# A selective-scan layer: du*B of six steps made by ScalarE in token layout and transposed into PSUM by TensorE; GpSimd makes eight steps instead of ten

## The edit

Six steps (MOVED: 5, 9, 13, 18, 28, 31) leave the VectorE and GpSimd lists, and GpSimd's list POOLED goes from ten to eight. So 18 steps are left to VectorE. For the moved steps, du of two channel blocks is transposed by TensorE once for each half of a chunk into token layout (128 tokens x 256 channels, four blocks), through the work banks, and copied to `du_t` by ScalarE; B is transposed likewise (`b_t`). For each moved step ScalarE multiplies each of the four token blocks by a column of `b_t` as a per-partition scale, into the single buffer `du_b`; TensorE transposes the eight 128x128 blocks back, straight into the two PSUM slots that the scans read. dA of these steps goes to SBUF as for the VectorE steps. Five pieces for the work banks are added to the table, and their numbers and banks are dealt anew. To make room, `pick` keeps one column a state and is broadcast when it is read, and half of `yg` lives in `sp_e`.

```diff
-    POOLED = (2, 5, 9, 12, 16, 18, 21, 23, 25, 28)
-    OWNED = STEPS - len(POOLED)
+    POOLED = (2, 6, 10, 15, 17, 20, 23, 25)
+    MOVED = (5, 9, 13, 18, 28, 31)
+    SCALE_AT = {5: 3, 9: 7, 13: 11, 18: 16, 28: 26, 31: 29}
+    OWNED = STEPS - len(POOLED) - len(MOVED)
+    FILLED = OWNED + 2 * len(MOVED)
     SLOTS = 4
-    USES = [(k, role) for k in range(STEPS) for role in ((0, 1) if k in POOLED else ("spread", 0, 1))]
+    USES = [(k, role) for k in range(STEPS) for role in ((0, 1) if k in POOLED or k in MOVED else ("spread", 0, 1))]
...
-    PIECES = {g: at for g, at in ([(HS0 + i, (i, 1)) for i in range(4)] + [(CONV0 + i, (4 + 2 * i, 2)) for i in range(4)]
-                                  + [(YT2, (12, 1)), (YT2 + 1, (13, 1)), (XP, (14, 2)), (OUT0, (16, 2)), (OUT1, (18, 1))]
-                                  + [(DT0 + i, (19 + i, 1)) for i in range(4)] + [(YT0, (22, 1)), (YT0 + 1, (23, 1))]
+    PIECES = {g: at for g, at in ([(DU[0][0], (0, 1)), (HS[0], (0, 1)), (DU[0][1], (1, 1))] + [(HS[i], (i, 1)) for i in (1, 2, 3)]
+                                  + [(CONV0 + i, (4 + 2 * i, 2)) for i in range(4)] + [(YT2, (12, 1)), (YT2 + 1, (13, 1))]
+                                  + [(DU[1][0], (13, 1)), (DU[1][1], (14, 1)), (XP, (14, 2)), (OUT0, (16, 2)), (OUT1, (18, 1))]
+                                  + [(DT0 + i, (19 + i, 1)) for i in range(4)] + [(YT0, (22, 1)), (YT0 + 1, (23, 1)), (BT, (24, 1))]
...
+        du_t, du_b, b_t = m.sb("du_t", [P, TB, 2 * P]), m.sb("du_b", [P, TB, 2 * P]), m.sb("b_t", [P, 2, TB, NS])
...
+            def du_by_tokens(c, p, q, i):
+                pe.wait_ge(s_du, c * IB + (2 + 2 * q))
+                for tb in (2 * i, 2 * i + 1):
+                    for j in range(2):
+                        at = (tb % 2) * 2 * P + j * P
+                        mm = nc.tensor.transpose(p_w[:, BANK[DU[q][i]], at:at + P], du[:, p, 2 * q + j, tb * P:(tb + 1) * P], ident_sb[:, :])
+                mm.then_inc(s_wk, 1)
...
+            def bu_from_tokens(c, p, k, j):
+                if k not in MOVED:
+                    return
+                pe.wait_ge(s_a, c * len(MOVED) + (MOVED.index(k) + 3))
+                wait_slot(pe, c, k, j)
+                for tb in range(TB):
+                    mm = nc.tensor.transpose(p_q[:, slot(p, k, j), tb * P:(tb + 1) * P], du_b[:, tb, j * P:(j + 1) * P], ident_sb[:, :])
+                mm.then_inc(s_bb, 1)
...
                     if k + SPREAD_AHEAD < STEPS:
                         spread(c, p, k + SPREAD_AHEAD)
+                        bu_from_tokens(c, p, k + SPREAD_AHEAD, 0)
...
                     for at, g, i, n in issue_order(first, last):
                         if at == k:
                             piece(c, 1 - p, nhalf, g, i, n, first, last)
+                    if k + SPREAD_AHEAD < STEPS:
+                        bu_from_tokens(c, p, k + SPREAD_AHEAD, 1)
...
+            def empty_du(c, q, i):
+                act.wait_ge(s_wk, count(c, DU[q][i]) + 1)
+                nc.scalar.copy(du_t[:, 2 * i:2 * i + 2, :], p_w[:, BANK[DU[q][i]], :].rearrange("p (t n) -> p t n", t=2)).then_inc(s_wkf, 1)
+
+            def scale_du(c, p, k):
+                i, n = MOVED.index(k), k % NS
+                act.wait_ge(s_wkf, count(c, DU[k // NS][1]) + 1)
+                if i == 0:
+                    at_least(act, s_bb, filled(c + -1, MOVED[-1]) + 2)
+                else:
+                    act.wait_ge(s_bb, filled(c, MOVED[i - 1]) + 2)
+                for tb in range(TB):
+                    op = nc.scalar.activation(du_b[:, tb, :], du_t[:, tb, :], ACT.Copy, scale=b_t[:, p, tb, n:n + 1])
+                op.then_inc(s_a, 1)
...
+                    for moved in MOVED:
+                        if SCALE_AT[moved] == k:
+                            scale_du(c, p, moved)
                     if k + AHEAD < STEPS:
                         decay(c, p, k + AHEAD)
...
             def times_b(c, p, k):
-                if k in POOLED:
+                if k in POOLED or k in MOVED:
                     return
...
                 for j in range(2):
-                    dve.wait_ge(s_bu, c * (2 * OWNED) + (i * 2 + j + 1))
-                    dve.wait_ge(s_da, c * (2 * OWNED) + (i * 2 + j + 1))
+                    if k in MOVED:
+                        dve.wait_ge(s_bb, filled(c, k) + (j + 1))
+                    else:
+                        dve.wait_ge(s_bu, c * (2 * OWNED) + (owned(0, k) * 2 + j + 1))
+                    dve.wait_ge(s_da, c * (2 * in_sbuf(STEPS)) + (i * 2 + j + 1))
```

More of the change, by code:

```diff
@@ L769, in mamba @@
     TB = T // P
-    HS0, CONV0, YT2, XP, OUT0, OUT1, DT0, YT0, GATE0, G = 0, 4, 8, 10, 11, 12, 13, 17, 19, 23
-    BANK = [0, 1, 0, 1, 0, 1, 0, 1, 0, 1, 0, 1, 1, 1, 0, 1, 0, 1, 0, 1, 0, 1, 0]
-    OLD, OWN = (YT2, YT2 + 1, OUT0, OUT1), (YT0, YT0 + 1)
+    HS, DU, CONV0, YT2, XP, OUT0, OUT1, DT0, YT0, BT, GATE0, G = (1, 3, 4, 5), ((0, 2), (12, 13)), 6, 10, 14, 15, 16, 17, 21, 23, 24, 28
+    BANK = [1, 0, 1, 0, 1, 0, 1, 0, 1, 0, 1, 0, 1, 0, 1, 0, 0, 0, 1, 0, 1, 0, 1, 0, 1, 0, 1, 0]
+    OLD, OWN = (YT2, YT2 + 1, OUT0, OUT1), DU[0] + DU[1] + (YT0, YT0 + 1)
     FIRST = G - len(OLD) - len(OWN)
-    PIECES = {g: at for g, at in ([(HS0 + i, (i, 1)) for i in range(4)] + [(CONV0 + i, (4 + 2 * i, 2)) for i in range(4)]
-                                  + [(YT2, (12, 1)), (YT2 + 1, (13, 1)), (XP, (14, 2)), (OUT0, (16, 2)), (OUT1, (18, 1))]
-                                  + [(DT0 + i, (19 + i, 1)) for i in range(4)] + [(YT0, (22, 1)), (YT0 + 1, (23, 1))]
+    PIECES = {g: at for g, at in ([(DU[0][0], (0, 1)), (HS[0], (0, 1)), (DU[0][1], (1, 1))] + [(HS[i], (i, 1)) for i in (1, 2, 3)]
+                                  + [(CONV0 + i, (4 + 2 * i, 2)) for i in range(4)] + [(YT2, (12, 1)), (YT2 + 1, (13, 1))]
+                                  + [(DU[1][0], (13, 1)), (DU[1][1], (14, 1)), (XP, (14, 2)), (OUT0, (16, 2)), (OUT1, (18, 1))]
+                                  + [(DT0 + i, (19 + i, 1)) for i in range(4)] + [(YT0, (22, 1)), (YT0 + 1, (23, 1)), (BT, (24, 1))]
                                   + [(GATE0 + i, (25 + i, 1)) for i in range(TB)])}
@@ L790, in owned, with filled, in_sbuf @@
     def owned(c, k):
-        return c * OWNED + (k - sum(i < k for i in POOLED))
+        return c * OWNED + (k - sum(i < k for i in POOLED) - sum(i < k for i in MOVED))
+    def filled(c, k):
+        return c * FILLED + (k - sum(i < k for i in POOLED) + sum(i < k for i in MOVED))
+    def in_sbuf(k):
+        return k - sum(i < k for i in POOLED)
     def slot(p, k, role):
@@ L839, in mamba @@
         keep_now = m.sb("keep_now", [P, 2])
-        pick_sb = m.sb("pick", [P, NS, P], BF16)
+        pick_sb = m.sb("pick", [P, NS], BF16)
         xn_sb = m.sb("xn", [P, 2, KC, T])
@@ L852, in mamba @@
         carry = m.sb("carry", [P, 2, STEPS, 2])
-        yg, out_sb = m.sb("yg", [P, IB, T]), m.sb("out", [P, 2, 2, C])
+        du_t, du_b, b_t = m.sb("du_t", [P, TB, 2 * P]), m.sb("du_b", [P, TB, 2 * P]), m.sb("b_t", [P, 2, TB, NS])
+        yg, out_sb = m.sb("yg", [P, 2, T]), m.sb("out", [P, 2, 2, C])
         p_q = m.ps("q", [P, SLOTS, T])
         p_y, p_w = m.ps("y", [P, 2, T]), m.ps("w", [P, 2, T])
-        s_w, s_a, s_taps = m.sem("weights"), m.sem("a"), m.sem("taps")
+        s_w, s_a, s_taps = m.sem("weights"), m.sem("a_or_scaled"), m.sem("taps")
         s_xn, s_st = ([m.sem(f"{k}{i}") for i in range(2)] for k in ("xn", "stored"))
@@ L863, in mamba @@
         s_dt, s_du = m.sem("dt"), m.sem("du")
-        s_bb, s_da, s_bc = m.sem("b_spread"), m.sem("da"), m.sem("bc_in_dram")
+        s_bb, s_da, s_bc = m.sem("b_spread_or_moved"), m.sem("da"), m.sem("bc_in_dram")
         s_c = [m.sem(f"c_loaded{i}") for i in range(CRING)]
@@ L909, in _ @@
             sp.dma_start(w_dt[0:BCR + RK, :], w_dtT).then_inc(s_w, 16)
-            sp.dma_start(du[:, 0, :, :].rearrange("p a n -> p (a n)"), pick[:, :, :].rearrange("p a n -> p (a n)")
-                         ).then_inc(s_w, 16)
+            sp.dma_start(du[:, 0, 0, 0:NS], pick[:, :]).then_inc(s_w, 16)
             for i in range(2):
@@ L1001, in gated, with b_by_tokens @@
                 mm.then_inc(s_wk, 1)
+            def du_by_tokens(c, p, q, i):
[5 more added lines that the diff above has]
+                mm.then_inc(s_wk, 1)
+            def b_by_tokens(c):
+                R = BCR + RK
+                pe.wait_ge(s_wkf, count(c, XP) + 1)
+                for tb in range(TB):
+                    mm = nc.tensor.transpose(p_w[:, BANK[BT], tb * R:(tb + 1) * R], rest[:, tb * P:(tb + 1) * P], ident_sb[0:R, 0:R])
+                mm.then_inc(s_wk, 1)
             def products(c, pn, half, g):
                 w = p_w[:, BANK[g], :]
-                if g < CONV0:
-                    if g == 0:
+                if g in HS:
+                    cb = HS.index(g)
+                    if cb == 0:
                         pe.wait_ge(s_xn[pn], half * 16 + 16)
```

(49 more changed lines are left out.)

## The computation

```python
hs, gate = jnp.split(x @ W_in.T, 2, axis=-1)
hs = silu(causal_conv4(hs, conv_w) + conv_b)                  # u
dt_r, Bm, Cm = jnp.split(hs @ W_x.T, [R, R + N], axis=-1)     # R = N = 16
dt = softplus(dt_r @ W_dt.T + b_dt)
A = -jnp.exp(A_log)

def step(state, inp):                                         # over the tokens
    dt_t, B_t, C_t, u_t = inp
    dA = jnp.exp(dt_t[:, :, None] * A)
    state = dA * state + dt_t[:, :, None] * B_t[:, None, :] * u_t[:, :, None]
    y = jnp.einsum('bin,bn->bi', state, C_t)
    return state, y

y = (ys + hs * Dp) * silu(gate)
return y @ W_out.T
```

## Where the time went without the edit

| what | value |
|---|---|
| median of three executions | 9235.33 us (9231.93 to 9237.92) |
| the profiled execution's own time | 9236.31 us |
| its span | 9234.2 us |
| TensorE matmul busy | 7899.7 us, 86% of the span |
| VectorE (DVE) busy | 7443.9 us, 81% |
| GpSimd (POOL) busy | 6859.5 us, 74% |
| ScalarE (ACT) busy | 5603.4 us, 61% |

### One profiled run, no edit

The page is one execution under the profiler, slowest core; times in us unless marked ns, Lnnn a source line. Parts: engine busy times, 40 slices in busy tenths (PEclk is TensorE's granted clock), DMA queues, the critical chain, the costliest instruction groups (busy, mean ns, idle before and its releaser), DMA issues. The chain is left out here.

```text
span 9234.2 us, 145703 instructions
## 1 busy us (share of the span) xinstructions
PE 7899.7 (86%) x39122; PEld 5361.1 (58%) x39122; DVE 7443.9 (81%) x8586; ACT 5603.4 (61%) x9566; POOL 6859.5 (74%) x3316
## 2 busy tenths in 40 slices
PE   9999999987888888888888888888888888888789
PEld 2775577654555555555555555555555555555578
DVE  7004400218999999999999999999999999999986
ACT  1222122337777777777777777777777777777763
POOL 0000000008999999999999999999999999999972
PEclk9999999998999999999999999999999999999989
DMA  0000000443444444444444444444444444444352
GB/s 26 14 14 28 5 14 20 120 127 113 123 128 125 127 127 125 127 126 125 128 127 128 125 125 128 128 127 125 126 127 128 127 125 125 127 129 125 121 173 81
DMA packets 610624, 985.61 MB, mean 107 GB/s; under 512 B 60275, under 2 KB 245591, under 8 KB 600519
## 3 DMA queue, kind: packets, MB, share of 16 engines
q1 hardware_dynamic: 600647, 909.34, 30.9%
q0 software_dynamic: 9216, 67.11, 4.0%
HBM read 812.65 MB, written 96.47 MB: 98 GB/s over the span
## 5 line engine op out<-in xcount | busy, mean ns | idle before, releaser
L1377 POOL TENSOR_TENSOR mm_hc<-mm_h,mm_c 128x1024 f32<-128x1024 f32 x2048 | 4810.5, 2387 | 89.1 <-DVE mm_h L1325 79.4
L1325 DVE TENSOR_TENSOR_SCAN mm_h<-mm_da,mm_carry,mm_p_q 128x512 f32<-128x512 f32 x2816 | 3443.1, 1264 | 0.0
L1073 PEld LDWEIGHTS mm_p_y<-mm_ident,mm_hc 128*128 128x128 f32 x16384 | 2044.3, 148 | 463.7 <-issue 320.7
L1073 PE MATMUL mm_p_y<-mm_ident,mm_hc 128*128 128x128 f32 x16384 | 2272.2, 285 | 4.8 <-POOL mm_hc L1377 4.7
L1205 ACT ACTIVATE mm_da<-mm_dt,mm_a 128x512 f32<-128x512 f32 x2816 | 1871.0, 716 | 196.9 <-DMA mm_dt<-mm_sp_e 178.9
L1306 DVE TENSOR_TENSOR mm_p_q<-mm_du,mm_p_q 128x512 f32<-128x512 f32 x2816 | 1787.7, 681 | 107.9 <-POOL mm_du L1361 66.2
L1318 DVE TENSOR_TENSOR_SCAN mm_h<-mm_p_q,mm_carry,mm_bu 128x512 f32<-128x512 f32 x1280 | 1561.8, 1262 | 33.8 <-POOL mm_bu L1368 30.0
L1368 POOL TENSOR_TENSOR mm_bu<-mm_du,mm_b 128x1024 f32<-128x1024 f32 x640 | 1517.5, 2371 | 33.5 <-DMA mm_b<-bc 32.0
L1054 PE MATMUL mm_p_q<-mm_parts,mm_pick 128*128 128x512 bf16 x1408 | 572.1, 406 | 822.0 <-DVE mm_h L1325 611.5
L1193 ACT ACTIVATE mm_p_q<-mm_dt,mm_a 128x512 f32<-128x512 f32 x1280 | 864.1, 686 | 389.8 <-DVE mm_h L1325 233.6
L1043 PE MATMUL mm_p_w<-mm_hs,mm_taps 128*128 128x512 f32 x2048 | 962.8, 592 | 0.0
(11 more groups left out here) (236 smaller groups left out, 9279.7 us busy)
## 6 DMA issues: line engine op xcount, KB each, us to landing
mm_c<-bc SPq DMA_DIRECT2D x2048, 256.0 KB, 3.3
mm_b<-bc SPq DMA_DIRECT2D x640, 256.0 KB, 3.5
mm_dt<-mm_sp_e POOLq DMA_DIRECT2D x64, 1024.0 KB, 7.7
xn<-fc_xn SPq DMA_DIRECT2D x256, 128.0 KB, 2.1
mm_xn<-xn SPq DMA_DIRECT2D x64, 512.0 KB, 4.9
mix<-mm_out SPq DMA_DIRECT2D x128, 256.0 KB, 3.7
co_xo<-mix SPq DMA_DIRECT2D x128, 256.0 KB, 2.8
at_xT<-in_xT SPq DMA_DIRECT2D x4, 2048.0 KB, 10.4
```

The source lines that it names most:

```text
L1073: mm = nc.tensor.matmul(y_block(tb, j), hc[:, k % HB, j, tb * P:(tb + 1) * P], ident_sb[:, :], is_transpose=True, start=False, stop=(k % N ...
L1325: nc.vector.tensor_tensor_scan(h[:, k % 4, j, :], da[:, k % 4, j, :], p_q[:, slot(p, k, j), :], carry[:, p, k, j:j + 1], ALU.mult, ALU.add ...
L1377: nc.gpsimd.tensor_tensor(hc[:, k % HB, :, :], h[:, k % 4, :, :], c_sb[:, k % CRING:k % CRING + 1, :].broadcast_to([P, 2, T]), ALU.mult).t ...
```

## A guess before measuring

VectorE and GpSimd were taken to bound the scan stage together; 4.7 us less on both over 64 chunks takes 300 us off 9235, to 8935, and 50 us of new waits make 8985 (8 in 10 between 8915 and 9120).

## Measured

The edit cost 4.6% of the run time.

The changed kernel takes 9653.65 us (9643.04 to 9670.45), before 9233.63: ratio 1.0457, interval 1.0439 to 1.0476. It is slower by 420 us, 6.6 us for each of the 64 chunks.

The account below looks back on a forecast made before the run.

Parts of the forecast that it names:

- Both limits fall by 4.7 us a chunk, the idle time stays, 300 us in all: Scan stage: VectorE and GpSimd each give back 4.7 us a chunk, idle 1.3 us kept; 300 us go, giving 8935.
- Six us more for TensorE, 94 of 100; 13.5 us more for ScalarE, 90 of 100: Scan stage, per chunk: added transposes, scalings and evacuations fit on the two engines with room, though with little slack.
- 0.45 was estimated: ScalarE: each of the 24 scalings of 128x256 takes 0.45 us, estimated from 0.634 us for 128x512.
- 0.44 was reckoned: TensorE: the added transposes cost 0.11 us each, from eight in 0.87 us.
- 0.8 us a chunk for new waits: Late scalings hold TensorE's queue, and with it the next spread and VectorE: estimated 50 us in all, giving 8985.
- case for the other side: ScalarE feeds six moved steps late by 1.0 us each: 6 us a chunk against 4.7 gained, 9320 us; slower 0.13.

## Review

### Why the prediction was wrong

The forecast was 8985 us (8915 to 9120), faster at 0.82. The kernel got slower, to 9653.65.

**What happened.** The main cause is that TensorE's in-order queue stands still until ScalarE has made the scalings, and VectorE behind it. With the same scalings made but not waited for, the kernel took 9292.93 us instead of 9653.65: 361 us, 5.6 us a chunk. TensorE's waits in the changed kernel, 4000 to 8000 us (35.7 chunks), are of the same size: it waited 192.6 us for the scalings (the first line; us in all, times, longest), 5.4 us a chunk.

```profile
PE mm_p_q L1087 <- ACT mm_du_b L1213: 192.6, 141, 3.0
...
PE mm_p_w L1019 <- ACT mm_sp_e L1197: 136.3, 72, 2.9
...
PE mm_p_q L1097 <- DVE mm_h L1399: 79.1, 63, 4.6
```

The loss of 420 us splits by these runs into a gain of 78 us when the six steps need almost nothing (one transpose of a constant at each half: 9155.96, a single execution), a cost of 137 us for all that is added but not waited for, that is the transposes, the pieces in the work banks with their copies, and the scalings (to 9292.93), and 361 us for the hand-off.

**Both limits fall by 4.7 us a chunk, the idle time stays, 300 us in all: right as busy time, wrong as time.** VectorE's busy time did fall, from 104.0 to 99.9 us a chunk, but its idle time did not stay. With one transpose of a constant left in place of the added work at each half of a moved step, the kernel gained 78 us, 1.2 us a chunk; 3.4 us came back as idle time, 2.6 of them waits for these transposes in TensorE's queue. How much would be gained without even them was not run. VectorE was full before because TensorE stood ready: in the kernel before TensorE waited for VectorE far longer than for ScalarE (its waits, 4000 to 8000 us, 38 chunks):

```profile
PE mm_p_q L1054 <- DVE mm_h L1325: 344.0, 311, 2.5
PE mm_p_q L1054 <- DVE mm_h L1318: 114.4, 111, 1.8
PE mm_p_w L1000 <- ACT mm_sp_e L1144: 74.9, 38, 2.0
PE mm_p_w L1043 <- ACT mm_parts L1157: 47.7, 38, 1.3
```

The first two are 12 us a chunk, most of the 17.8 us that TensorE was idle, and not spread evenly. Behind ScalarE's softplus burst (two table loads and a logarithm of 1.9 us) TensorE waited for ScalarE already (38.6 us at the gate projection), and a moved step just there (28) made VectorE wait 2 us even with a single transpose in place of four. In the changed kernel TensorE is idle for about as long, 18.1 us a chunk; what changed is whom it waits for.

**Six us more for TensorE, 94 of 100; 13.5 us more for ScalarE, 90 of 100: loads right, use of them wrong.** TensorE came to 842 of 1000 us, 94 us of the 112 us chunk; ScalarE to 786, 88 us of it, 11.6 us more than before. A scaling lasts 498 ns, but they overlap: four took 1.61 us from start to next start (5002.85 to 5004.46 in the timeline after), 0.40 each, where 0.45 was estimated. Four transposes took 0.48 us from start to next start (5004.69 to 5005.17 there), where 0.44 was reckoned. The prediction read the rest as room. It was not: TensorE's waits for ScalarE rose from 5.1 to 14.8 us a chunk, and those for VectorE fell from 12.4 to 2.2. An engine at 79% held up one at 84%, and that one VectorE.

The Trainium skill, "Perfetto Trace Analysis", section "Optimizing Scalar/DVE Operations", has this case: "If Scalar/Vector aren't saturated, but are causing bubbles on other engines, breaking up instructions may allow work to be completed sooner." The trace agrees with the first half (ScalarE 786 of 1000 us, TensorE waiting 14.8 us a chunk for it); breaking instructions up was not run.

**0.8 us a chunk for new waits: the step that failed most, a term far too small.** VectorE's idle time grew by 10.9 us a chunk. The prediction's own case for the other side, six scalings late by 1.0 us each and 9320 us, had the mechanism and nearly its price: 6 us a chunk against 5.6 measured. It got too little weight (slower: 0.13), and it still fell short by 330 us, since it kept the whole gain of 4.7 us where 1.2 came, and had nothing for the other 137 us, 2.1 us a chunk. The lateness is not even: asking for the scalings of step 28 seven steps earlier, ahead of the burst, gave back 170 us alone (9483.74) and ended TensorE's wait for them there. The rest of its waits for scalings, 2.5 us a chunk, is at steps 31, 9 and 18.

**The 137 us of pieces and transposes.** VectorE's wait for spreads is 107.0 us in 37.7 chunks with the pieces (scalings not waited for), and 17.6 us in 38.5 without: 2.4 us a chunk, 150 us in 64 chunks. It lies at step 16, after the four pieces that now share steps 13 and 14 and two banks, behind ScalarE's silu. TensorE is not short of time there: in the changed kernel it stands still for 136.3 us in 35.7 chunks, 3.8 us a chunk, until ScalarE has emptied a bank (L1019 above), and its clock then falls (last section). Emptying one of those banks sooner moved the wait to the next piece and not the time (9646.93). So the cause is argued from the waits; no run took this wait alone away.

**Could order alone save it?** Not in the orders tried. With the second half of each moved step's transposes ahead of the work-bank piece, and the scalings of step 28 asked for seven steps earlier, the kernel took 9463.97 us: VectorE's waits for transposes fell from 256.6 to 34.6 us in 4000 us, and those for spreads rose from 101.8 to 182.8.

### What to carry to other kernels

Busy shares add up; waits between in-order queues do not. Before moving work from the full engine to two with room, look up what each of the two waits for at the very steps where the work would land: here 12 us a chunk of TensorE's slack were waits for VectorE; they fell to 2 us, while its waits for the new supplier, ScalarE, rose from 5 to 15. A product that passes through two engines should be asked for ahead of the supplier's bursts, as moving one request by seven steps was worth 170 us; and a run that leaves out nearly all of the added work tells early how much there is to win with the products handed over in the same places (78 us here, not 300).

### What the runs showed of the hardware

TensorE often ran slower after such a wait. In the chunk shown it stood still for 1.9 us, did a piece, stood still for 3.0 us, did four transposes and a sum of y, and then did the next projection piece, four matmuls, in 3.41 us. The granted clock in that stretch was 0.52, so the lower of its two levels (1.2 GHz), against 1.00 just behind it:

```profile
5006.20:5009.40 3.20, 3.20 (x6) 0.52 0.66 197
5009.50:5015.00 5.50, 4.46 (x27) 1.00 0.00 0
```

In the next chunk, after the same wait, the same piece took 1.88 us:

```profile
5116.91 0.65 PE L1087 MATMUL mm_p_q<-mm_ident,mm_du_b 128*128 128x128 f32 x4 [3.00 <-ACT mm_du_b L1213]
5117.40 1.04 PE L1116 MATMUL mm_p_y<-mm_ident,mm_hc 128*128 128x128 f32 x8
5118.28 1.88 PE L1076 MATMUL mm_p_w<-mm_w_in,mm_xn 128*128 128x512 f32 x4
```

From 4000 to 8000 us the piece ran slow in 18 of 35 chunks, where the second half of step 28 came 1.5 us later for it. At step 16 the first half of the x projection, behind the 2.9 us wait for a bank, ran slow in 31 of 36 chunks, and in none of the kernel before:

```profile
5070.34 0.80 PE L1019 MATMUL mm_p_w<-mm_ident,mm_du 128*128 128x128 f32 x4 [2.94 <-ACT mm_sp_e L1197]
5070.93 3.52 PE L1076 MATMUL mm_p_w<-mm_u,mm_w_x 128*112 128x512 f32 x4
```

So a wait for ScalarE could cost more than its own length. The clock was not lower as a whole: its mean from 4400 to 5400 us is 0.95 in both kernels.

A 128x128 fp32 transpose has a duration of 278 ns in the records (L1087 of the changed kernel), but eight in a row, a sum of y, took 0.88 us from start to next start, 0.11 us each (5117.40 to 5118.28 above). The Trainium skill, "TensorE: Matmul & The Clock Gate", section "Part 4: PE-mode transpose", gives about 275 ns for one of bf16 in a kernel; the trace agrees as to the single duration (fp32 here). What the queue pays is the smaller number.
